# Layer norms applied by ScalarE with per-partition scale and bias in place of VectorE

**Trace summary.** One profiled execution on the slowest core, in us unless ns is written; L12 is line 12 of the kernel. 1 busy time (PEld: TensorE's weight loads), 2 busy tenths in 40 slices (PEclk: granted clock), 3 DMA queues, 4 the chain that ended last, 5 costly groups with the idle time before them and its releaser, 6 DMA issues. The chain is left out here.

```text
span 671.2 us, 9321 instructions
## 1 busy us (share of the span) xinstructions
PE 503.6 (75%) x3104; PEld 378.7 (56%) x3104; DVE 425.5 (63%) x1255; ACT 286.6 (43%) x504; POOL 232.4 (35%) x241
## 2 busy tenths in 40 slices
PE   0579998986997997899998996969934935245393
PEld 0468887763544544544545885857824933144393
DVE  6767857337775775777734785884544736586381
ACT  2344554431663654465576454643511305510130
POOL 7134444230231121212223443535531452227245
PEclk9979999987998997999999998998965976655597
DMA  7500000413321421522106000000012030011200
GB/s 246 153 1 0 2 1 1 132 33 95 119 93 49 144 72 29 161 71 63 60 26 251 0 17 2 28 5 24 10 33 77 26 95 4 16 47 46 75 25 30
DMA packets 32879, 39.63 MB, mean 59 GB/s; under 512 B 4706, under 2 KB 21632, under 8 KB 32576
## 3 DMA queue, kind: packets, MB, share of 16 engines
q1 hardware_dynamic: 30784, 35.21, 17.1%
q0 software_dynamic: 2048, 3.83, 1.7%
HBM read 24.52 MB, written 14.81 MB: 59 GB/s over the span
## 5 line engine op out<-in xcount | busy, mean ns | idle before, releaser
L471 POOL TENSOR_TENSOR act<-act,xf 128x512 f32<-128x512 f32 x64 | 84.7, 1323 | 132.7 <-ACT xf L578 109.4
L841 DVE TENSOR_REDUCE tile_max<-ps 128x4 f32<-128x512 f32 x160 | 104.5, 685 | 35.3 <-PE ps L1214 17.6
L828 DVE TENSOR_TENSOR act<-sil,ps 128x512 f32<-128x512 f32 x72 | 49.2, 684 | 68.3 <-ACT sil L571 68.1
L1171 PEld LDWEIGHTS ps<-wds,act 128*128 128x128 f32 x576 | 77.2, 195 | 9.0 <-POOL act L471 2.8
L587 ACT ACTIVATE arena_f<-ps 128x512 f32<-128x512 f32 x112 | 62.4, 599 | 40.8 <-PE ps L1227 40.5
L1171 PE MATMUL ps<-wds,act 128*128 128x128 f32 x576 | 77.7, 278 | 2.4 <-POOL act L471 2.4
L1227 PE MATMUL ps<-arena_r,krow 128*128 128x512 f32 x160 | 73.0, 465 | 0.2
L1211 PE MATMUL ps<-arena_r,qrow 128*128 128x512 f32 x160 | 71.6, 462 | 1.2 <-DVE xs L833 1.1
L1110 PE MATMUL ps<-cst,xn 128*128 128x128 f32 x96 | 19.5, 339 | 69.8 <-DVE xn L740 67.3
L571 ACT ACTIVATE sil<-ps 128x512 f32<-128x512 f32 x72 | 43.1, 598 | 52.8 <-PE ps L1094 52.7
L1092 PE MATMUL ps<-xh,wuh 128*128 128x512 f32 x144 | 59.6, 414 | 0.0
(11 more groups left out here) (195 smaller groups left out, 1109.7 us busy)
## 6 DMA issues: line engine op xcount, KB each, us to landing
arena_f<-in_w SPq DMA_DIRECT2D x2, 2048.0 KB, 10.4
qrow<-q_rows SPq DMA_DIRECT2D x16, 192.0 KB
arena_r<-k_rows SPq DMA_DIRECT2D x64, 48.0 KB
krow<-k_rows SPq DMA_DIRECT2D x16, 192.0 KB
arena_r<-q_rows SPq DMA_DIRECT2D x64, 48.0 KB
disp<-empty SPq DMA_DIRECT2D x2, 1056.0 KB, 7.8
xd<-disp SPq DMA_DIRECT2D x16, 132.0 KB, 2.4
q_rows<-q_hi SPq DMA_DIRECT2D x8, 256.0 KB, 3.0
```

The costliest lines, as they stand in the source:

```text
L471: pool.tensor_tensor(act[:, n % 3, :], act[:, n % 3, :], cbs[m % 2], ALU.mult).then_inc(cw_done, 1)
L828: v.tensor_tensor(act[:, n % 3, :], sil[:, n % 2, :], GU[n % 2][:, 1, :], ALU.mult).then_inc(mul_done, 1)
L841: v.tensor_reduce(tile_max[g % 2][:, t, k, :], src, X, ALU.max).then_inc(max_done, 1)
L1171: ins = pe.matmul(YF[b % 2][:, P * j:P * j + P], act[:, n % 3, P * j:P * j + P], wds[:, (k - 1) % NK, :], start=(k == 0 and j == 0), stop= ...
```

**Starting point.**

| | before |
|---|---|
| median of 3 runs | 671.86 us (671.75 to 673.15) |
| profiled execution, its own time | 673.04 us |
| its span in the trace | 671.2 us |
| PE busy | 503.6 us (75%) |
| VectorE (DVE) busy | 425.5 us (63%) |
| ScalarE (ACT) busy | 286.6 us (43%) |
| GpSimd (POOL) busy | 232.4 us (35%) |
| mean granted TensorE clock | 0.882 |

**Task.**

```python
def _layernorm(x, axis=-1, eps=1e-05):
    m = jnp.mean(x, axis=axis, keepdims=True)
    v = jnp.var(x, axis=axis, keepdims=True)
    return (x - m) / jnp.sqrt(v + eps)

# x: (4, 512, 128) float32
x = x + 0.5 * _L0_ffn_ref(_layernorm(x), ...)   # 16 experts, 4 of them weighted per token, and a shared one
x = x + _L0_attn_ref(_layernorm(x), ...)        # 16 heads of 8, causal
x = x + 0.5 * _L0_ffn_ref(_layernorm(x), ...)
x = x + 0.5 * _L1_ffn_ref(_layernorm(x), ...)   # 8 experts, first choice, capacity 256
x = x + _L1_attn_ref(_layernorm(x), ...)        # gated linear recurrence over the 512 tokens
x = x + 0.5 * _L1_ffn_ref(_layernorm(x), ...)
```

**Patch.** ScalarE computes `x * rstd + shift` for each tile, with both as one value per partition. VectorE computes only `shift = -mean * rstd`, for four tiles at once, into a new tile with two buffers. The statistics ("S") and applies ("A") of the attention's norms are placed some units earlier. The step "A" on ScalarE stands at the end of a unit, behind its silu or exponential; on VectorE it stood, and stands, at the unit's beginning.

```diff
+        mshift = sb("mshift", [P, 2, TB])
...
-            for name, every, shift, count in (("S", UN * HG, -34, B), ("A", UN * HG, -30, B), ("T", UN * HG, -28, B),
+            for name, every, shift, count in (("S", UN * HG, -36, B), ("A", UN * HG, -33, B), ("T", UN * HG, -28, B),
...
         @block.scalar
...
+            def norm_apply(st, b):
+                L = ln[st, b]
+                sc.wait_ge(ln_shift, L + 1)
+                for j in range(TB):
+                    x = xs[:, TB * b + j, :]
+                    ins = sc.activation(tile(st, b, j), x[:, 0:P], ACT.Identity, bias=mshift[:, L % 2, j:j + 1],
+                                        scale=x[:, R_RSTD:ROW])
+                ins.then_inc(ln_xn, 1)
...
+                    for name, st, n in beside(key, i):
+                        if name == "A":
+                            norm_apply(st, n)
...
         @block.vector
...
             def norm_apply(st, b):
-                v.wait_ge(ln_rstd, ln[st, b] + 1)
-                for j in range(TB):
-                    x = xs[:, TB * b + j, :]
-                    ins = v.tensor_scalar(tile(st, b, j), x[:, 0:P], x[:, R_MEAN:R_RSTD],
-                                          x[:, R_RSTD:ROW], ALU.subtract, ALU.mult)
-                ins.then_inc(ln_xn, 1)
+                L = ln[st, b]
+                v.wait_ge(ln_rstd, L + 1)
+                if L >= 2:
+                    v.wait_ge(ln_xn, L - 1)
+                sl = slice(TB * b, TB * b + TB)
+                v.scalar_tensor_tensor(mshift[:, L % 2, :], xs[:, sl, R_MEAN], -1.0, xs[:, sl, R_RSTD],
+                                       ALU.mult, ALU.mult).then_inc(ln_shift, 1)
```

More of the change, by code:

```diff
@@ L183, in build @@
         dve = sem("dve")
-        ln_stat, ln_rstd, ln_xn = sem("ln_stat"), sem("ln_rstd"), sem("ln_xn")
+        ln_stat, ln_rstd, ln_shift, ln_xn = (sem(n) for n in ("ln_stat", "ln_rstd", "ln_shift", "ln_xn"))
         xt_hi, xt_lo = sem("xt_hi"), sem("xt_lo")
```

**Outcome.** The edit cost 1.1% of the run time.

The changed kernel takes 679.6 us (median of 4 runs, 677.58 to 682.63) against 672.0 us before, a ratio of 1.0114 with a 95% interval of 1.0067 to 1.016. It is slower by 7.6 us (4 to 11 us by that interval); the forecast was 665.5 us, range 660 to 674. One execution of the kernel before, beside the last two experiments, took 1,024.2 us where the nine others took 669.2 to 674.3 us, and is in no median here.

A forecast was written before the change was run, and what follows sets the result against it. It took TensorE to wait at the start for applies held by GpSimd, and to be busiest in the feed-forward stages. Sum: 671.9 - 10.5 + 5 + 1 - 1.5 = 665.9, say 665.5 us, range 660 to 674.

The forecast's parts named there:

- The first apply is held up by GpSimd; ScalarE starts the transposes 10.5 us earlier.: Start: VectorE's first apply waits for GpSimd's zeroing; on ScalarE, transposes start near 10.3 us instead of 20.9, gaining 10.5 us.
- The rival: Start: the small two-input shift is itself held until zeroing ends; 10.5 us not won, near 676 us; chance one in five.
- Four operations take about 1 us.: First apply on ScalarE: four 128x128 operations started 0.2 to 0.3 us apart take about 1 us, judged by a cast.
- Nine transposes in the feed-forward stages lose 0.3 to 0.9 us each, about 5 us.: Two feed-forward stages, TensorE busiest: small operation, handoff and apply behind silu cost nine transposes 0.3 to 0.9 us each, about 5.
- The serial norms at the end cost about 1 us.: End of kernel: about eight serial norms add 0.3 us each, less VectorE time freed; about 1 us lost.
- VectorE relief gives back 1 to 2 us ahead of the routing weights.: Ahead of the routing weights: VectorE, relieved of the applies, gives back perhaps 1 to 2 us.

The follow-up runs named there:

- the last two experiments: ScalarE for first norm and last two layers, with recurrence's third and fourth norm back on VectorE: 666.8 us; kernel before with ScalarE for first norm and attention: 658.0 us.

**Why the prediction was wrong.**

**The main cause.** The kernel is slower by 7.6 us because ScalarE's apply is longer and later than VectorE's at norms that TensorE waits for, or would have had just in time: in the profiled executions the two feed-forward stages lost 3.0 and 11.5 us and the rest behind them 8.0 us, together more than the 9.1 us won at the start and the 5.1 us in the attention. That the loss comes from the applies there is shown by giving them back: with ScalarE applying only the first norm and the attention's four, those stages took 110.9, 125.0 and 185.3 us instead of 115.2, 136.9 and 194.3, and the kernel 658.0 us. The length is shown by one run: with each norm applied by two ScalarE operations of two tiles instead of four of one (the second tile of a pair with the first one's scale and bias) the kernel took 668.0 us instead of 679.6. What stands in front on ScalarE is shown by another: with VectorE applying the third and fourth norm of the recurrence, which on ScalarE stood behind sigmoids, the kernel took 666.8 us instead of 673.1.

The forecast's sum, term by term, against the profiled executions: start 10.5 us forecast, 9.1 us won; feed-forward stages 5 us forecast, 14.5 us lost; serial norms at the end 1 us forecast, 8.0 us lost; relief of VectorE 1 to 2 us forecast, 5.1 us won, but in the attention and not where it was forecast. The two losses are the steps that failed.

**"The first apply is held up by GpSimd; ScalarE starts the transposes 10.5 us earlier."** The mechanism was right, the term somewhat too large. The transposes started at 10.18 us, 10.7 us earlier, and the forecast of 10.3 us met that in part by luck: the cast ahead of the apply started at 7.45 us instead of 7.97, and the four operations took 1.64 us instead of 1. In the run with ScalarE applying the first norm alone they started at 12.07 us, with nearly the same gain, as VectorE's multiply behind the first silu shows: 20.9 us in the changed kernel, 21.2 us there, 30.1 us before. So the start is worth about 9 us; in the changed kernel a 16-element tensor_scalar of VectorE, held by the rest of the zeroing for 1.76 us, took the difference. With ScalarE applying the first norm alone the kernel took 664.0 us, 8.7 us under before, so the gain lasts. The rival, that the small two-input operation would be held as well, did not happen: it took 0.17 us during the zeroing. The row on which the rival rested, a two-input operation of 1,766 ns, was another case: GpSimd was multiplying two tiles then, from 40.51 to 42.33 us, and not zeroing one. The Trainium skill, "SBUF — State Buffer", section "Who interferes with whom", says that a VectorE instruction with two SBUF inputs contends with a GpSimd instruction that reads SBUF and not with one that only writes it, and that tensor_scalar can enter a mode that uses the port pair shared with GpSimd and then contends with it. The traces agree: 0.17 us beside the zeroing and 1,766 ns beside the multiply for two-input operations, 13,076 ns (before) and 1.76 us (after) for tensor_scalars beside the zeroing.

**"Four operations take about 1 us."** Too short. They take 1.64 us, against 1.11 us on VectorE; this error is inside the loss at every later norm. The 0.2 to 0.3 us from start to start were read from casts, which have neither a scale nor a bias per partition; the apply has both and starts every 0.39 us. The Trainium skill, "ScalarE: Activation LUTs", section "What ACT_TABLE_LOAD costs", gives 186 ns plus 0.833 ns per element, 93 ns more for each per-partition operand, and 93 ns of overlap. An estimate from these figures is 479 ns for 128 elements and 1.64 us for four in a row; the trace has 480 ns and 1.64 us.

**"Nine transposes in the feed-forward stages lose 0.3 to 0.9 us each, about 5 us."** This step failed by its size: the two stages lost 3.0 and 11.5 us, 14.5 in place of 5. At one norm read in the trace the loss was 0.17 us for the shift, 0.75 us behind the silu and 0.52 us for the longer apply, 1.44 us and not 0.3 to 0.9. In the second stage TensorE's wait for the apply grew from 3.6 to 10.0 us. What was missed altogether is that TensorE also slows: there the same matmuls took 112.7 us instead of 107.8 at a mean granted clock of 0.91 instead of 0.95. The time behind the silu was not won by order: with the apply ahead of the silu, at all norms but one, the kernel took 685.1 us, since the silu and the multiply after it then came late.

**"The serial norms at the end cost about 1 us."** This step failed too. The rest behind the second feed-forward stage lost 8.0 us in the profiled executions, where TensorE's wait for the apply grew by 8.1 us, and the eight norms of the recurrence and the last expert layer cost 9.1 us by medians (673.1 against 664.0 us, applying them on ScalarE or not, each time with the first). The forecast counted 0.3 us for each and took ScalarE for free there. It was not free for the third and fourth norm of the recurrence: a table load and two sigmoids (1.28 and 1.26 us) stand ahead of the third apply in ScalarE's program, and two sigmoids ahead of the fourth. Applying these two on VectorE won 6.3 us by medians of two groups of runs and 5.9 us in that rest of the profiled executions; their shorter apply there is part of it.

**"VectorE relief gives back 1 to 2 us ahead of the routing weights."** Not seen in the feed-forward stages, which only lost; TensorE's wait for the routing weights went from 7.8 to 9.1 us in all. The relief came in the attention instead, for which the sum had no term: 5.1 us in the changed kernel, and 6.0 us by medians of two groups of runs when ScalarE applied the attention's norms from their earlier places beside the first (658.0 against 664.0 us). TensorE's wait for the apply fell there from 6.5 to 1.7 us. Whether the engine or the earlier places did it stays open.

**What to carry to other kernels.**

Moving an operation to a less busy engine is worth what its old engine was blocked for, and costs what it takes longer on the new engine plus whatever stands in front of it in that engine's program. So move it one instance at a time: here the first norm and the attention's four gave about 14 us (658.0 us against 672.2 beside it), and the others took more than that back. Measure the gain where the work goes on: the transposes came 10.7 us earlier, the multiply behind them 9.1 us. Price the operation by a row with the same kind of operands, not by a cast of the same shape.

**What the runs showed of the hardware.**

- GpSimd's zeroing held one VectorE tensor_scalar for 13,076 ns, across thirteen memsets one after the other; it ended only with the last of them. A tensor_scalar of 16 elements was held 1.76 us in the same way; two-input operations beside the same memsets were not (0.17 and 0.43 us). Beside a GpSimd multiply, which reads two tiles, a two-input operation of 128x512 took 1,766 ns instead of 682. The two engines' timelines of the kernel before show it: VectorE's operation ended 0.56 us after GpSimd's, and GpSimd's took 1.82 us against a mean of 1.32.

```profile
40.51 1.82 POOL L471 TENSOR_TENSOR act<-act,xf 128x512 f32<-128x512 f32 x1 [3.64 <-ACT xf L578]
...
41.12 1.77 DVE L748 SCALAR_TENSOR_TENSOR xs<-xn,xs 128x512 f32<-128x512 f32 x1
```

- More waits of TensorE went with a lower granted clock, so that they cost more than their length. In the second feed-forward stage its waits for the apply and for the transposed tile's low part were 3.6 us before, 7.2 us with two operations to a norm, 10.0 us in the changed kernel and 10.7 us with the apply ahead of the silu; the granted clock averaged 0.95, 0.93, 0.91 and 0.90, and the same 660 matmul records kept TensorE busy 107.8, 109.8, 112.7 and 115.2 us. No run changed the waits alone. The clock also differs between executions of the same code: the attention took 219.3 and 216.7 us with identical instructions, TensorE being busy 193.3 us at 0.94 and 190.4 us at 0.95.
- A ScalarE operation with scale and bias per partition takes 480 ns at 128x128 and 591 ns at 128x256. The second 128 columns add 111 ns, so most of the 480 ns does not depend on the width.
